# Attention by pairs of query tiles: scores with the keys on the partitions, maxima and division taken along the way

## The diff under test

Scores are computed with keys as weights (128 of them) and a pair of query tiles, 256 queries, as columns, so that probabilities come out with keys on the partitions and need no transposes. The maximum over keys is taken in three steps: over the eight key tiles by DVE (`key_max`), then over the partitions after two transposes of a 128 x 256 tile (`key_max_T`, `query_max`), then spread back over the partitions by two more transposes of a broadcast column (`spread_top`); DVE subtracts it while it moves the scores out of PSUM (`distances`). ACT takes the exponential in place in SBUF and copies the high half; the low half is a subtraction on POOL. The sum over keys comes from two columns of ones that stand behind the values (258 columns). The rank-one addend becomes a row (`rrow`), added with the division in `attention_out`; the maximum is taken from that result before it is transposed. All 16 values are computed ahead of the loop. Weight copies stand inside ACT's `softmax`. In the feed-forward step the order of the first gate and up products, the units on POOL and the places of the maxima change, one rounding goes to ACT, the second down transposes move behind the spread of the maximum, and 14 `keep_warm` matmuls there become five.

```diff
-POOL_UNITS = [1, 3, 5, 7, 9]
+POOL_UNITS = [2, 4, 6, 8, 9]
...
+def low_half_on(g, k):
+    return "dve" if g == NP - 1 and k > 0 else "pool"
...
-        def softmax(j):
-            act.wait_ge(nb_ready, j + 1)
-            if j >= 2:
-                act.wait_ge(t_ps, 2 * (j - 1))
-            if j >= 4:
-                act.wait_ge(o_ready, j - 3)
-            act.activation(prob[:, j % 2, :], ps[:, 2 * (j % 2):2 * (j % 2) + 2, :], ACT.Exp,
-                           bias=col("nb", j % 2), scale=ATT_SCALE,
-                           accum_out=col("ls", j % 4)).then_inc(p_ready, 1)
...
+        def softmax(g, between={}):
+            for k in range(4):
+                act.wait_ge(d_ready, 4 * g + k + 1)
+                act.activation(prob[:, 2 * k:2 * k + 2, :], prob[:, 2 * k:2 * k + 2, :], ACT.Exp,
+                               scale=ATT_SCALE).then_inc(p_ready, 1)
+                if k == 0 and g >= 2:
+                    act.wait_ge(o_ps, 2 * (g - 1))
+                act.wait_ge(p_ready, 4 * g + k + 1)
+                copy(pth[g % 2][:, 2 * k:2 * k + 2, :], prob[:, 2 * k:2 * k + 2, :], pth_ready)
+                if k in between:
+                    between[k]()
...
+        for g in range(2, NP):
+            extra_read(("out", g - 2))
+            if g in after_scores:
+                extra_read(after_scores[g])
+            softmax(g, {2: lambda: extra_read(after_attend[g])} if g in after_attend else {})
...
+        def key_max(g, h):
+            dve.wait_ge(s_ps, 2 * g + h + 1)
+            ins = dve.tensor_reduce(kmax[:, h, :], flat(ps[:, 2 * h:2 * h + 2, :]).rearrange("p (k q) -> p q k", k=4),
+                                    X_AXIS, ALU.max)
+            if h:
+                link(ins)
+                dve.tensor_tensor(kmax[:, 0, :], kmax[:, 0, :], kmax[:, 1, :], ALU.max).then_inc(kmax_ready, 1)
...
+        def query_max(g):
+            t = tcol[:, 2 * g:2 * g + 2]
+            dve.wait_ge(kmaxT_ps, g + 1)
+            link(dve.tensor_reduce(col("mx", 0, 2), ps[:, MAXB, 0:QP].rearrange("p (t k) -> p t k", t=2), X_AXIS,
+                                   ALU.max))
+            link(dve.tensor_tensor(col("m2", 0, 2), col("mx", 0, 2), t, ALU.add))
+            dve.tensor_tensor(col("nb", 0, 2), col("m2", 0, 2), t, ALU.subtract).then_inc(top_ready, 1)
...
+        def distances(g, between={}):
+            dve.wait_ge(top_ps, g + 1)
+            link(dve.tensor_copy(qmax, ps[:, MAXB, QP:2 * QP]))
+            for k in range(4):
+                if g >= 1:
+                    e = low_half_on(g - 1, k)
+                    dve.wait_ge(ptl_ready[e], low_halves(g - 1, k, e))
+                dve.tensor_tensor(prob[:, 2 * k:2 * k + 2, :], ps[:, k, :].rearrange("p (k q) -> p k q", k=2),
+                                  qmax.unsqueeze(1).broadcast_to([P, 2, QP]), ALU.subtract).then_inc(d_ready, 1)
+                if k in between:
+                    between[k]()
...
+        def attention_out(g, tiles=(0, 1)):
+            dve.wait_ge(o_ps, 2 * g + tiles[-1] + 1)
+            for t in tiles:
+                link(dve.reciprocal(col("rl", t), ps[:, o_bank(g, t), D:D + 1]))
+            if g >= 1:
+                dve.wait_ge(misc_ps, misc_at[("out", g - 1)] + 1)
+            else:
+                dve.wait_ge(rrow_ready, 1)
+            for t in tiles:
+                dve.scalar_tensor_tensor(out=on_s[:, t, :], in0=ps[:, o_bank(g, t), 0:D], scalar=col("rl", t),
+                                         in1=rrow[:, g // PPB, :], op0=ALU.mult,
+                                         op1=ALU.add).then_inc(o_ready, 1)
+            dve.wait_ge(o_ready, 2 * g + tiles[-1] + 1)
...
+        for g in range(1, NP):
+            if g >= 2:
+                key_max(g, 0)
+            key_max(g, 1)
+            if g in after_scores:
+                extra_lo(after_scores[g])
+            query_max(g)
+            distances(g)
+            attention_out(g - 1)
+            out_max(g - 1)
+            if g <= IC:
+                ffn_weight_scales((g - 1) // 2, (g - 1) % 2)
+        prob_lo(NP - 1)
...
         x_round(1, 1)
         dve.tensor_scalar(gus[:], wsc[:, 0:12], col("sx"), None, ALU.mult).then_inc(scales_ready, 1)
-        for n in range(2, NH):
-            for c in range(DC):
-                x_round(n, c)
+        x_round(2, 1)
...
-        def prob_T(j):
-            pe.wait_ge(p_ready, j + 1)
-            for a in range(2):
-                if j == 0:
-                    pe.wait_ge(vl_ready, EARLY_V)
-                elif j < NT - 1:
-                    pe.wait_ge(ptl_ready, 2 * j + a - 1)
-                for k in range(4):
-                    last = pe.transpose(ps[:, probT_bank(j, a), k * P:(k + 1) * P],
-                                        prob[:, j % 2, (4 * a + k) * P:(4 * a + k + 1) * P], ident[:])
...
+        def scores(g, between={}):
...
+            for k in range(TPB):
+                if g >= 1 and k % 2 == 0:
+                    pe.wait_ge(d_ready, 4 * (g - 1) + k // 2 + 1)
+                if k in between:
+                    between[k]()
+                t = slice(k * P, (k + 1) * P)
+                last = three_passes(ps[:, k // 2, k % 2 * QP:(k % 2 + 1) * QP],
+                                    [(x1h[:, b, c, t], x1l[:, b, c, t], queries(xh, g, c), queries(xl, g, c))
+                                     for c in range(DC)])
...
+        def key_max_T(g):
+            pe.wait_ge(kmax_ready, g + 1)
+            for t in range(2):
+                last = pe.transpose(ps[:, MAXB, t * P:(t + 1) * P], kmax[:, 0, t * P:(t + 1) * P], ident[:])
+            last.then_inc(kmaxT_ps, 1)
...
+            scores(g, {4: lambda: do_extra(("out", g - 2))} if g >= 2 else {4: rank_rows})
+            if g in after_scores:
+                do_extra(after_scores[g])
+            attend(g - 1, {(0, 15): lambda: key_max_T(g), (1, 3): lambda: spread_top(g)})
+            if g in after_attend:
+                do_extra(after_attend[g])
+        attend_last()
...
         spread_max(col("am"), AMAX_BANK).then_inc(amT_ps, 1)
-        keep_warm(0, 14)
+        do_extra(at_end[-1])
+        keep_warm(0, 5)
...
+        unit(1)
+        hidden_max(0, 2)
+        unit(3)
+        hidden_max(3)
+        hidden_max(2)
+        unit(5)
+        hidden_max(5)
+        hidden_max(4)
+        unit(7)
+        hidden_max(6, 2)
+        unit(10)
+        hidden_max(8)
+        hidden_max(10)
+        hidden_max(9)
+        dve.wait_ge(hm_ready, NMAX)
+        dve.tensor_reduce(col("hm"), hmax[:, 0:NMAX], X_AXIS, ALU.max).then_inc(hm_ready, 1)
```

More of the change, by code:

```diff
@@ new lines, in _ @@
+            dve.wait_ge(x1T_ready, DC * NH)
+            rank_one_vectors()
+            for v in range(NT - 2):
+                if v == 4:
+                    key_max(0, 0)
+                    rank_one_columns()
+                    key_max(0, 1)
+                value_lo(v, value_bank(v))
+                if v == 9:
+                    dve.wait_ge(vl_ready, 2)
+                    query_max(0)
+            distances(0, {k: lambda v=v: value_lo(v, value_bank(v)) for k, v in ((0, NT - 2), (1, NT - 1))})
@@ new lines, in key_max_T, with spread_top @@
+            def key_max_T(g):
[3 more added lines that the diff above has]
+                last.then_inc(kmaxT_ps, 1)
+            def spread_top(g):
+                pe.wait_ge(top_ready, g + 1)
+                for t in range(2):
+                    last = pe.transpose(ps[:, MAXB, QP + t * P:QP + (t + 1) * P], col("nb", t).broadcast_to([P, P]),
+                                        ident[:])
+                last.then_inc(top_ps, 1)
@@ L1353, in _, with rank_rows @@
-            attend(NT - 2)
-            attend(NT - 1)
-            for item in misc_order[misc_at[("out", NT - 2)]:]:
-                if item[0] == "out":
-                    out_T(item[1])
-                else:
-                    do_extra(item)
+            def rank_rows():
+                pe.wait_ge(ql_ready, DC + 1)
+                pe.wait_ge(rcol_ready, DC)
+                for b in range(B):
+                    for c in range(DC):
+                        last = pe.transpose(ps[:, MISC, b * D + c * P:b * D + (c + 1) * P],
+                                            col("rcol", c * B + b).broadcast_to([P, P]), ident[:])
+                last.then_inc(rrow_ps, 1)
@@ new lines, in rank_column @@
+            def rank_column(m):
+                if m == 0:
+                    pe.wait_ge(vxc_ready, 2 * B)
+                    pe.wait_ge(vl_ready, 2)
+                for k in range(DC):
+                    for n, (w, v) in enumerate(((wvf[:, DC + k, :], "vx"), (wvf[:, k, :], "vc"))):
+                        last = pe.matmul(ps[:, MISC, 2 * m:2 * m + 2], w[:, m * P:(m + 1) * P], col(v, k * B, B),
+                                         start=(k == 0 and n == 0), stop=(k == DC - 1 and n == 1))
+                return last
@@ new lines, in _ @@
+            values(range(4))
```

(10 more changed lines are left out.)

520 lines of the change are left out of this document (257 added, 263 removed).

## What the kernel has to compute

```python
X = concat([broadcast(X1), X2], -1)              # X1: one condition vector for each batch
Q2 = X2 @ Wq2 + bq2;  K2 = X2 @ Wk2 + bk2;  V = X @ Wv + bv
A1 = Q1 @ K1.T * s                               # the same value for all queries and keys
A2 = Q2 @ K2.T * s
A = softmax(A2) - alpha * softmax(A1)
out = A @ V                                      # 1024 x 1024 by 1024 x 256, for each batch
# then a quantised feed-forward step:
scale = sigmoid(clip) * max(abs(out)) / 127      # one maximum over all tokens
xq = clip(round(out / scale))
h = silu(xq @ gate.T) * (xq @ up.T)              # 704 hidden features, weights quantised by row
h = quantised by its own maximum;  y = h @ down.T
```

## Where the time went without the edit

| | |
|---|---|
| runs | 237.16, 237.18, 238.05 us; median 237.18 |
| the profiled execution | 237.16 us, of which the span from the first to the last instruction is 235.3 us |
| PE busy | 223.8 us, 95% of the span |
| DVE, ACT, POOL busy | 148.9, 123.6 and 73.7 us |
| mean granted TensorE clock | 0.998 |
| transfers during the attention | next to none |

### Profiler output for the unedited kernel

How to read it: one execution, slowest core, us unless ns; L and a number is a source line. 1 busy time by engine, 2 the same in 40 slices (tenths; PEclk the granted TensorE clock), 3 DMA queues, 4 the chain that set the end, 5 groups by cost and what they waited for, 6 DMA issues and landing times.

```text
span 235.3 us, 3916 instructions
## 1 busy us (share of the span) xinstructions
PE 223.8 (95%) x1468; PEld 185.8 (79%) x1468; DVE 148.9 (63%) x323; ACT 123.6 (52%) x224; POOL 73.7 (31%) x98
## 2 busy tenths in 40 slices
PE   7689999999999999999999999999999999997991
PEld 6689899888998899988999898989999644453380
DVE  0634435895566566775778446545545597999974
ACT  3357825663435345334533454455445769985870
POOL 8440832234000000750845200000000065673782
PEclk9999999999999999999999999999999999999999
DMA  6980008400000000000000000000000000000035
GB/s 164 321 322 0 0 3 265 128 0 3 0 0 3 0 0 3 0 3 0 3 0 0 3 0 0 3 1 0 3 0 3 1 0 0 3 0 0 0 143 216
DMA packets 6970, 9.37 MB, mean 40 GB/s; under 512 B 788, under 2 KB 4904, under 8 KB 6952
## 3 DMA queue, kind: packets, MB, share of 16 engines
q1 hardware_dynamic: 6480, 8.85, 11.2%
q10 hardware_dynamic: 152, 0.26, 0.4%
q0 software_dynamic: 320, 0.01, 0.1%
HBM read 7.02 MB, written 2.10 MB: 39 GB/s over the span
## 4 chain that ended last, share of the span: by engine, by line
PE 80%; DVE 12%; issue 3%; ACT 2%; POOL 2%; POOLq 0%; DVEq 0%
PE ps L1061 55%; PE ps L1242 6%; DVE hmax L884 4%; PE ps L1045 2%; PE ps L1458 2%; PE ps L1377 2%; DVE hid L879 2%; PE ps L1282 1%; PE ps L1053 1%; PE ps L1111 1%; PE ps L1093 1%; PE ps L1441 1%; POOL hid L1017 1%; DVE hi L941 1%; PE ps L1133 1%
## 5 line engine op out<-in xcount | busy, mean ns | idle before, releaser
L1061 PE MATMUL ps<-vh,pth 128*128 128x256 f32 x128 | 37.4, 292 | 0.3 <-DVE ptl L622 0.3
L1061 PE MATMUL ps<-vl,pth 128*128 128x256 f32 x128 | 36.1, 282 | 0.0
L1061 PE MATMUL ps<-vh,ptl 128*128 128x256 f32 x128 | 36.1, 282 | 0.0
L491 ACT ACTIVATE prob<-ps,small 128x1024 f32<-128x1024 f32 x16 | 17.9, 1116 | 21.8 <-DVE small L774 21.8
L506 ACT ACTIVATE outT<-ps,small 128x128 f32<-128x128 f32 x32 | 10.0, 366 | 33.3 <-PE ps L1282 33.3
L1061 PE MATMUL ps<-x1h,xh 128*128 128x512 f32 x64 | 26.2, 409 | 0.0
L772 DVE TENSOR_REDUCE small<-ps 128x1 f32<-128x1024 f32 x16 | 19.6, 1223 | 10.1 <-PE ps L1061 9.9
L1061 PE MATMUL ps<-x1h,xl 128*128 128x512 f32 x64 | 25.2, 393 | 0.0
L1061 PEld LDWEIGHTS ps<-vh,pth 128*128 128x128 f32 x128 | 24.4, 191 | 0.9 <-issue 0.9
L1061 PE MATMUL ps<-x1l,xh 128*128 128x512 f32 x64 | 25.0, 390 | 0.0
L1061 PEld LDWEIGHTS ps<-vl,pth 128*128 128x128 f32 x128 | 24.5, 191 | 0.0
(11 more groups left out here) (238 smaller groups left out, 551.4 us busy)
## 6 DMA issues: line engine op xcount, KB each, us to landing
result<-yst SPq DMA_DIRECT2D x8, 256.0 KB, 2.1
xn<-in_x SPq DMA_DIRECT2D x2, 512.0 KB, 8.2
xn<-in_x SPq DMA_DIRECT2D x3, 256.0 KB, 6.4
wdn<-in_L_ffn_w_down SPq DMA_DIRECT2D x1, 704.0 KB, 6.1
wgn<-in_L_ffn_w_gate SPq DMA_DIRECT2D x1, 640.0 KB, 4.3
wun<-in_L_ffn_w_up SPq DMA_DIRECT2D x1, 640.0 KB, 4.8
a<-in_L_ffn_aux_weight SPq DMA_DIRECT2D x2, 256.0 KB, 5.9
wvf<-in_L_cond_Wv SPq DMA_DIRECT2D x1, 512.0 KB, 9.9
```

The source lines that it names most:

```text
L491: act.activation(prob[:, j % 2, :], ps[:, 2 * (j % 2):2 * (j % 2) + 2, :], ACT.Exp, bias=col("nb", j % 2), scale=ATT_SCALE, accum_out=col( ...
L1061: last = pe.matmul(dst, a, b, start=(n == 0), stop=(n == len(passes) - 1))
```

## Timing with the edit

Faster: a run takes 4.2% less time than it did.

The changed kernel takes 227.38 us in the median of four runs (227.23, 227.27, 227.50, 229.51), the kernel before beside it 237.62 (237.16 to 238.89): a ratio of 0.958 with a 95% interval of 0.954 to 0.961. The runs of one kernel start at a lowest cluster, within 0.3 us of each other, and spread from there by up to 2.8 us (three profiles from the upper part have DVE's first steps 0.8 us later, behind eight small PE matmuls that take 1.70 us instead of 1.07; why, is not settled), so questions of less than 1 us are decided here by those lowest clusters and by the profiles.

What follows compares the result with a forecast made beforehand. The prediction took PE to bound the attention and DVE the feed-forward loop. From 237.2 us, -8.4 (PE work), +1.2 (stalls), -1.2 (last output to spread) and -0.5 (feed-forward) gave 228.3 us, range 225.8 to 232.5.

Steps and rivals of the forecast that it cites:

- Part 1: PE work in the attention: transposes of probabilities and old score matmuls go, new score matmuls and small transposes come, -8.4 us.
- Part 2: Whether the other engines keep up with PE in the attention: three places with stalls, less waits that go, +1.2 us.
- (a): Attention prologue: values wait for a bank behind DVE's score reductions, 0.2 us; the addend's row for a low half, 0.2.
- (b): Weight copy inside ACT's softmax ends after output transposes need its bank: 0.25 us for three weights, 0.75 in all.
- No stall, with 0.1 us to spare: Loop over pairs in the attention: scores, maxima and subtractions never stop PE; tightest in the two pairs without a query.
- (c): Last pair of the attention: ACT delivers probabilities a chunk every 1.3 us with a weight copy between, 0.35 us.
- Part 3: From the attention's last output to the spread of the maximum: 1.7 us instead of 2.9, so -1.2 us.
- Part 4: Feed-forward loop: DVE, the limit, loses one rounding and some idle time; shorter filler 0; -0.5 us, between -1.3 and +0.8.
- Layer 0: 0: Layer 0: DVE makes one low half more (0.68 us) while it waits for ACT, POOL one less; no change.
- The price I couldn't read: DVE's `key_max` reduction, reading PSUM 256 columns between elements: taken as 1.22 us, upper bound 2.4.
- The upper bound's 231.8: Kernel time with `key_max` reductions at 2.4 us: prologue loses 1.1, two pairs without a query 1.2 each.
- The rival of DVE as the bound: Loop over pairs: slow strided reduction makes DVE's pair outlast PE's; gain gone at 3.2 us, 243 at 3.5; chance 0.08.

Runs made afterwards that it cites:

- the experiment with four transposes: Changed kernel with each transpose of an attention output issued four times; lowest runs 237.45 and 237.51 us, median 238.81, ratio 1.004 to the kernel before.
- two passes: Changed kernel without the matmuls of the probabilities' low halves with the values in the seven pairs inside the loop; lowest runs 219.99 and 220.15 us.
- the kernel with three reductions: Changed kernel with each strided reduction of the scores over keys issued three times in a row; 254.2 us at the lowest, median 255.41, ratio 1.076.

## Looking back

### Why the prediction was right, and where it was not

- **Part 1, PE's count** was the right step: -6.8 for the stage against -7.2 for parts 1 and 2 together, and the experiment with four transposes shows that the stage follows PE's count. Pairs with a query took 13.76 us (predicted 13.8).
- **Part 2, the stalls.** The total of 1.2 was near (1.6, if part 1's count is taken as exact), their places were not. (a) The prologue's wait was there, some 0.3 us. (b) The weight copies cost nothing: in each of the three pairs the copy ended 0.26 to 0.28 us before the transposes started (144.95 and 145.21 in one); with two passes the stall appears, 0.5 us. "No stall, with 0.1 us to spare" in the pairs without a query was wrong: PE waited there for the key maximum, 0.21 us in one of them, and the last two pairs took 13.42 and 13.31 us against 12.83 by the prices. Part of this is the lock found in Layer 0, by which DVE's maximum of two SBUF tiles came 0.22 us late there. (c) was about 0.25.
- **Part 3**, the last output to the spread: -1.3 against -1.2, read from the landmarks alone; no experiment takes it apart.
- **Part 4**: -0.72 against -0.5, by another cause. I gave it to DVE's shorter list and priced the filler at nothing, looking only at the clock. The filler alone is worth 0.95, more than the whole gain of the stage: with 14 idle matmuls the new loop would be 0.2 longer than the old one. DVE's busy share (18.49 of 20.00 us) was no proof that it is the limit: in the same window PE has 19.35. The prediction took DVE for the limit; that held before the change and not after it, where PE's unbroken row of gate and up products sets the loop and its start, which is where the filler stood.
- **Layer 0: 0** is the step that failed, and the 1.07 us there are more than the 0.9 between forecast and result. I priced the moved subtraction by its 0.68 us on DVE and asked only what is late next, not what POOL's instruction did to DVE while it ran. A row of DVE on four columns that takes 1.25 us was in the trace of before. That the time still came within 0.9 is in part luck: the attention brought 0.4 less than forecast, Layer 0 and parts 3 and 4 together 1.4 more.
- **The price I couldn't read** was 1.22. The Trainium skill's figures for sources that hop at every element ("Vector Engine (DVE) Microarchitecture Reference", section "Measured stream behaviour on trn2"; 1.9 to 2.6 us by my estimate from them) stand there for SBUF, and this read of PSUM, 1217 ns, does not show them.
- **Rivals.** The upper bound's 231.8 was somewhat low: its step has 3.5 us for reductions of 2.4, and reductions of 2.5 cost 4.9. The rival of DVE as the bound was right in its mechanism and too cheap: at 3.7 us a reduction the kernel takes 254, since a wait of 0.8 a pair and the clock come on top, and the prologue loses 4.0.

### What to carry to other kernels

Where an engine is busy for a whole stage, count its instructions and check one loop of waits behind it: here count and waits together gave the stage within 0.4 us, and the same kernel with 13.4 us taken from PE gave back only 7.2, because the next loop stood so close. When two engines are both busy for over nine tenths of a stage, follow the chain of waits, and follow it again after the change: here it moved from DVE to PE. Before a POOL instruction is moved, look at what DVE does during it: a short DVE instruction that takes far longer than its size and ends together with a POOL one is a sign of this lock, and a wait on POOL can be worth as much as the move. An idle filler is work too; price it by where it ends against the moment its successor's input is ready.

### What the hardware did that I had not expected

- DVE and POOL can shut each other out for a whole instruction, even where DVE has four columns to work on: 0.17 to 1.25 us. The same holds for small steps in the loop: the maximum of two SBUF tiles took 425 ns alone and 651 beside POOL's weight instructions. The reductions over PSUM never showed it (1193 to 1225 ns in 16).
- A reduction that reads PSUM with 256 columns from element to element takes no longer than over adjacent columns, 1217 and 1223 ns.
- In the kernel with three reductions, two idle stretches of PE, 2.59 and 2.62 us long and 16.6 us apart, ended differently: after the first the granted clock was 1.00, after the second 0.50 for 2.7 us. An earlier one of 2.59 us, before 66.16, was followed by 0.52 in the next 3 us. So the length of the idle stretch alone does not decide; what does, stays open.
